# Mixture stage transposed, weights spread by TensorE, position network on 32 columns

### What is the reference?

```python
x = x + attn(cond_moe(x, g, ...))                 # mixture, then attention A
x = x + ffn(cond2(x, mask, ..., null_kv, ...))    # attention B, then two MoE loops

def cond_moe(x, g, wt, wg, w_gate, w_up, w_down, sw_gate, sw_up, sw_down):   # E=8, M=64, G=64
    scores = softmax((x @ wt.T + repeat(g @ wg.T, s)) / 2)
    topk_w, topk_idx = top_k(scores, 2)
    topk_w = topk_w / (topk_w.sum(-1, keepdims=True) + 1e-20)
    gp = leaky(einsum('th,ehm->etm', x, w_gate))
    up = einsum('th,ehm->etm', x, w_up)
    y_all = einsum('etm,emh->eth', gp * up, w_down)
    y = (y_all[topk_idx, arange(T)[:, None], :] * topk_w[..., None]).sum(1)
    return y + leaky(x @ sw_gate) * (x @ sw_up) @ sw_down

def rel_pos_bias(n, w0, b0, g0, w1, b1, g1, w2, b2):      # position network of attention B
    h = silu(ln(pos @ w0 + b0, g0))
    h = silu(ln(h @ w1 + b1, g1))
    return (h @ w2 + b2)[i - j + n - 1]

def cond2(x, ...):                                        # attention B, 16 heads of 64
    q = l2norm(ln(x, g_norm) @ Wq) * q_scale
    k = l2norm(concat(null_k, xn @ Wkv[:, :64])) * k_scale
    attn = softmax(mask(q @ k * 8 + rel_pos_bias))        # the second softmax
    return ln(attn @ v @ Wout, g_out)
```

### What does the change do?

The mixture's gate and up products are formed transposed (weights stationary, tokens as columns), and their results have the layout that the down products take. The routing weights are widened to 512 columns by VectorE and transposed by TensorE in four pieces. The position network works on 32 columns with features on partitions; its layer norms take squares from a second product. The identity, the centring matrix and the tie table are made by GpSimd, not loaded; rows that were loaded repeated 128 times come as one row and are spread by a product. `wqkv` has a transfer of its own, and `downs` is ahead of `main`. VectorE makes the high part of expert 3's weights; the low part of expert 2 moves to GpSimd, which does three splits ahead of its part of the second softmax (two before), and ScalarE makes the high part of expert 4 before the second query gain.

```diff
-WARM = {"start": 6, "rel_copy": 1, "h_gu": 1, "yT": 1, "kj": 0, "rel2": 1, "wout_c": 1, "b_prob": 0, 
-        "z0": 1, "z1": 0}
+WARM = {"start": 6, "gates": 3, "ups": 2}
...
+            sp.dma_start(pair_sb[:], pair).then_inc(d["pair"], 16)
             sp.dma_start(gates_sb[:], gates).then_inc(d["gates"], 16)
             sp.dma_start(ups_sb[:], ups).then_inc(d["ups"], 16)
+            sp.dma_start(downs_sb[:].rearrange("p u n -> p (u n)"), downs).then_inc(d["downs"], 16)
             sp.dma_start(main_sb[:], main).then_inc(d["main"], 16)
-            sp.dma_start(rel_in_sb[:], rel_in).then_inc(d["rel_in"], 16)
-            sp.dma_start(downs_sb[:].rearrange("p u n -> p (u n)"), downs).then_inc(d["downs"], 16)
-            sp.dma_start(rows_sb[:], rows).then_inc(d["rows"], 16)
+            sp.dma_start(wqkv_sb[:], w_qkv).then_inc(d["wqkv"], 16)
...
+            def rel_center(n):
+                pe.wait_ge(s["rel_a"], n + 1)
+                pe.matmul(ps[0:SEQ, 1, P:2 * P], rel_a[:], center[:], start=True, stop=True)
+                pe.matmul(ps[:, 1, SEQ:2 * SEQ], center[:], rel_a[:], start=True, stop=True).then_inc(s["rel_c_mm"], 1)
+            def rel_spread(n):
+                pe.wait_ge(s["rel_half"], n + 1)
+                pe.wait_ge(s["rel_g"], n + 1)
+                pe.matmul(ps[:, 1, 2 * SEQ:3 * SEQ], rel_stat[:, 3 * n + 2:3 * n + 3].broadcast_to([SEQ, P]),
+                          ident[0:SEQ, 0:SEQ], start=True, stop=True).then_inc(s["rel_half_mm"], 1)
             warm(WARM["start"], 7)
             pe.wait_ge(d["early"], 16)
             pe.matmul(ps[:, 0, 0:E], xT, early_at("wt"), start=True, stop=False)
-            pe.matmul(ps[:, 0, 0:E], early_at("condT", G), early_at("wg", G), start=False, stop=True).then_inc(s["logits"], 1)
+            warm(1, 7)
+            pe.wait_ge(s["cond"], 1)
+            pe.matmul(ps[:, 0, 0:E], cond_sb[:].rearrange("p b k -> p (b k)"), early_at("wg", G),
+                      start=False, stop=True).then_inc(s["logits"], 1)
+            warm(WARM["gates"], 7)
             pe.wait_ge(d["gates"], 16)
-            pe.matmul(ps[:, 4, :], xT, gates_sb[:, 0:GATE], start=True, stop=True).then_inc(s["gate_mm"], 1)
-            pe.matmul(ps[:, 5, 0:P], xT, gates_sb[:, GATE:], start=True, stop=True).then_inc(s["gate_mm"], 1)
+            for u in range(PAIRS):
+                mm = pe.matmul(ps[:, 4, u * P:(u + 1) * P], gates_sb[:, u * P:(u + 1) * P], xT, start=True, stop=True)
+            mm.then_inc(s["gate_mm"], 1)
+            pe.matmul(ps[:, 5, 0:P], gates_sb[:, GATE:], xT, start=True, stop=True).then_inc(s["gate_mm"], 1)
+            pe.wait_ge(d["pair"], 16)
+            pe.matmul(ps[:, 1, 0:SEQ], pair_at("rel_in"), pair_at("position")[:, 0:SEQ],
+                      start=True, stop=True).then_inc(s["rel_in_mm"], 1)
+            pe.wait_ge(s["made"], 3)
+            pe.wait_ge(s["rt_w"], 1)
+            for u in range(PAIRS):
+                mm = pe.transpose(ps[:, 6, u * P:(u + 1) * P],
+                                  w_wide[:, 2 * u:2 * u + 2, :].rearrange("p e m -> p (e m)"), ident[:])
+            mm.then_inc(s["spread_mm"], 1)
+            warm(WARM["ups"], 7)
             pe.wait_ge(d["ups"], 16)
-            pe.matmul(ps[:, 2, :], xT, ups_sb[:, 0:GATE], start=True, stop=True)
-            pe.matmul(ps[:, 3, 0:P], xT, ups_sb[:, GATE:], start=True, stop=True).then_inc(s["up_mm"], 1)
-            pe.wait_ge(d["main"], 16)
-            pe.wait_ge(d["rel_in"], 16)
-            pe.matmul(ps[:, 1, 0:P], rel_in_sb[:, 0:P], rel_in_sb[:, P:], start=True, stop=True).then_inc(s["rel_mm"], 1)
-            warm(WARM["rel_copy"], 7)
-            pe.wait_ge(s["rel_copy"], 1)
-            pe.matmul(ps[:, 1, 0:D], rel_a[:], center, start=True, stop=True).then_inc(s["rel_mm"], 1)
-            warm(WARM["h_gu"], 7)
-            pe.wait_ge(s["h_gu"], 1)
-            pe.wait_ge(s["gate_s"], 2)
-            pe.transpose(ps[:, 5, 0:P], h_a[:, GATE:], ident).then_inc(s["hT_mm"], 1)
+            pe.matmul(ps[:, 3, 0:P], ups_sb[:, GATE:], xT, start=True, stop=True).then_inc(s["up_mm"], 1)
             for half in range(2):
-                pe.wait_ge(s["h_w"], half + 1)
                 for i in range(2):
                     u = 2 * half + i
-                    mm = pe.transpose(ps[:, (0, 4)[half], i * P:(i + 1) * P], h_a[:, u * P:(u + 1) * P], ident)
-                mm.then_inc(s["hT_mm"], 1)
+                    mm = pe.matmul(ps[:, (2, 7)[half], i * P:(i + 1) * P], ups_sb[:, u * P:(u + 1) * P], xT, start=True, stop=True)
+                mm.then_inc(s["up_mm"], 1)
+            rel_center(0)
+            pe.wait_ge(s["gate_s"], 2)
+            pe.matmul(ps[:, 5, 0:ROW_W], pair_at("position"), pair_at("rows"), start=True, stop=True).then_inc(s["rows_mm"], 1)
             pe.wait_ge(d["downs"], 16)
             for n, u in enumerate((PAIRS, *range(PAIRS))):
-                pe.wait_ge(s["hT_a"], (1, 2, 2, 3, 3)[n])
-                mm = pe.matmul(ps[:, 2, 0:P], downs_sb[:, u, :], hT_a[:, u, :], start=(n == 0), stop=(n == PAIRS))
+                pe.wait_ge(s["h_up"], (1, 2, 2, 3, 3)[n])
+                mm = pe.matmul(ps[:, 0, 0:P], downs_sb[:, u, :], hT_a[:, u, :], start=(n == 0), stop=(n == PAIRS))
             mm.then_inc(s["yT_mm"], 1)
-            pe.wait_ge(s["rel_silu"], 1)
-            pe.transpose(ps[:, 1, 0:P], rel_c[:], ident).then_inc(s["rel_mm"], 1)
-            warm(WARM["yT"], 7)
-            pe.wait_ge(d["att"], 16)
+            pe.wait_ge(d["wqkv"], 16)
             pe.wait_ge(s["yT"], 1)
-            wqkv = att_at("wqkv")
+            wqkv = wqkv_sb
             pe.matmul(ps[:, 0, 0:P], wqkv[:, D:2 * D], yT[:], start=True, stop=True).then_inc(s["qk_mm"], 1)
             pe.matmul(ps[:, 3, 0:P], wqkv[:, 0:D], yT[:], start=True, stop=True).then_inc(s["qk_mm"], 1)
+            rel_spread(0)
...
-            pe.wait_ge(s["rel_copy"], 2)
-            pe.matmul(ps[:, 1, 0:P], main_at("rel_w1"), rel_a[:], start=True, stop=True).then_inc(s["rel_mm"], 1)
-            warm(WARM["kj"], 7)
...
-            pe.wait_ge(s["rel_copy"], 3)
-            pe.matmul(ps[:, 1, 0:D], rel_b[:], center, start=True, stop=True).then_inc(s["rel_mm"], 1)
+            pe.wait_ge(s["rel_silu"], 1)
+            pe.wait_ge(d["main"], 16)
+            pe.matmul(ps[:, 1, 0:SEQ], main_at("rel_w1"), rel_c[:, 0, :], start=True, stop=True).then_inc(s["rel_in_mm"], 1)
+            rel_center(1)
...
-            warm(WARM["rel2"], 2)
-            pe.wait_ge(s["rel_silu"], 2)
-            pe.transpose(ps[:, 1, 0:P], rel_c[:], ident).then_inc(s["rel_mm"], 1)
-            warm(WARM["wout_c"], 2)
+                if hp == 3:
+                    rel_spread(1)
...
+            pe.matmul(ps[:, 1, 0:CH], rel_c[:].rearrange("p b k -> p (b k)"), main_at("rel_w2"), start=True, stop=False)
+            pe.matmul(ps[:, 1, 0:CH], pair_at("position"), pair_at("b2"), start=False, stop=True).then_inc(s["rel_h_mm"], 1)
...
+            def rel_squares(n):
+                act.wait_ge(s["rel_c_mm"], n + 1)
+                act.activation(rel_sq[:], ps[0:SEQ, 1, P:2 * P], ACT.Square,
+                               accum_out=rel_stat[:, 3 * n:3 * n + 1]).then_inc(s["rel_ss"], 1)
+                copy(rel_g[:], ps[:, 1, SEQ:2 * SEQ], scale=early_at(("g0", "g1")[n])).then_inc(s["rel_g"], 1)
+            def rel_tanh(n):
+                act.wait_ge(s["rel_pre"], n + 1)
+                act.activation(rel_t[:], rel_b[:], ACT.Tanh).then_inc(s["rel_tanh"], 1)
+            act.wait_ge(s["rel_in_mm"], 1)
+            copy(rel_a[:], ps[:, 1, 0:SEQ]).then_inc(s["rel_a"], 1)
+            rel_squares(0)
+            act.wait_ge(s["rows_mm"], 1)
+            copy(rows_sb[:], ps[:, 5, 0:ROW_W]).then_inc(s["rows"], 1)
+            act.wait_ge(s["rows"], 1)
+            act.activation(scrap[:], row("null_k_row"), ACT.Square, accum_out=null_stat[:, 0:1]).then_inc(s["null_ss"], 1)
...
+            rel_tanh(0)
+            act.wait_ge(s["rel_in_mm"], 2)
+            act.activation(rel_a[:], ps[:, 1, 0:SEQ], ACT.Identity, bias=early_at("b1")).then_inc(s["rel_a"], 1)
+            rel_squares(1)
...
+            split_hi(4)
             query_gain(1)
-            split_hi(LOW_EARLY)
             exponential(0)
-            split_hi(LOW_EARLY + 1)
-            split_hi(LOW_EARLY + 2)
+            split_hi(5)
+            split_hi(6)
             exponential(1)
-            for e in range(LOW_EARLY + 3, E):
-                split_hi(e)
+            split_hi(7)
...
+            pool.memset(ones_f[:], 1.0).then_inc(s["made"], 1)
+            pool.memset(tie[:], 0.0).then_inc(s["made"], 1)
+            pool.memset(power[:], -0.5)
+            pool.wait_ge(s["made"], 2)
+            pool.affine_select(tie[:], tie[:], [[-1, E], [1, E]], ALU.is_ge, TIE, base=0, channel_multiplier=0).then_inc(s["tie"], 1)
+            link(pool.affine_select(ident[:], ones_f[:], [[-1, P]], ALU.is_equal, 0.0, base=0, channel_multiplier=1))
```

(120 more changed lines are left out.)

151 lines of the change are left out of this document (63 added, 88 removed).

### What does the profiler show before the change?

One profiled execution on the slowest core, in us unless ns is written; L12 is line 12 of the kernel. 1 busy time (PEld: TensorE's weight loads), 2 busy tenths in 40 slices (PEclk: granted clock), 3 DMA queues, 4 the chain that ended last, 5 costly groups with the idle time before them and its releaser, 6 DMA issues.

```text
span 67.4 us, 1612 instructions; the slowest of 8 cores (65.2 to 67.4 us)
## 1 busy us (share of the span) xinstructions
PE 60.0 (89%) x614; PEld 44.9 (67%) x614; DVE 38.2 (57%) x124; ACT 36.7 (54%) x98; POOL 17.3 (26%) x37
## 2 busy tenths in 40 slices
PE   5969799999995989958999898999999799999960
PEld 2254445896792768836334487788999687889950
DVE  0035445032889749569928413799962079999210
ACT  5110401444378996886972685778832538694300
POOL 2000050343659001500799932500000040000000
PEclk9999999999999999999559999999999999999999
DMA  0799999999999841000000000000000000000001
GB/s 0 190 155 232 296 289 307 332 331 284 265 281 310 272 198 54 0 5 15 0 0 0 0 0 0 0 0 10 0 0 0 0 0 0 0 0 0 10 0 39
DMA packets 3035, 6.53 MB, mean 97 GB/s; under 512 B 466, under 2 KB 852, under 8 KB 2900
## 3 DMA queue, kind: packets, MB, share of 16 engines
q1 hardware_dynamic: 3028, 6.43, 32.9%
HBM read 6.36 MB, written 0.07 MB: 95 GB/s over the span
## 4 chain that ended last, share of the span: by engine, by line
PE 71%; DMA 9%; ACT 6%; DVE 5%; issue 3%; SPq 1%; POOL 1%; POOLq 0%
PE ps L533 11%; DMA ups_sb<-in_ups 9%; PE ps L282 8%; PE ps L498 6%; PE ps L501 6%; PE ps L504 6%; PE ps L517 4%; PE ps L293 3%; PE ps L448 3%; PE ps L317 3%; PE ps L410 3%; ACT w_hi L603 2%; PE ps L377 1%; PE ps L439 1%; PE ps L526 1%
## 5 line engine op out<-in xcount | busy, mean ns | idle before, releaser
L282 PE MATMUL ps<-const-bfloat16-1.0 128*128 128x512 bf16 x27 | 10.8, 527 | 1.1 <-PEq L1162 0.8
L727 ACT ACTIVATE tanh_f<-ps,st_half_t 128x256 f32<-128x256 f32 x16 | 7.2, 470 | 1.7 <-PE ps L504 1.5
L771 POOL TENSOR_TENSOR w_lo<-w_sb,w_hi 128x512 fp32r<-128x512 f32 x5 | 6.4, 1302 | 4.3 <-ACT w_hi L603 4.3
L498 PE MATMUL ps<-w_hi,nT_hi 128*128 128x512 f32 x16 | 6.8, 426 | 0.7 <-ACT nT_hi L603 0.7
L1087 DVE SCALAR_TENSOR_TENSOR h_f<-ps,rt_w,a_f 128x256 f32<-128x256 f32 x16 | 6.9, 474 | 0.0
L282 PEld LDWEIGHTS ps<-const-bfloat16-1.0 128*128 128x128 bf16 x27 | 3.1, 125 | 5.3 <-issue 4.2
L501 PE MATMUL ps<-w_lo,nT_hi 128*128 128x512 f32 x16 | 6.5, 406 | 0.0
L504 PE MATMUL ps<-w_hi,nT_lo 128*128 128x512 f32 x16 | 6.0, 394 | 0.0
L603 ACT ACTIVATE hT_f<-ps 128x512 f32<-128x512 f32 (+1 forms) x8 | 4.4, 545 | 2.9 <-PE ps L517 1.9
L1082 DVE SCALAR_TENSOR_TENSOR a_f<-tanh_f,ps 128x256 f32<-128x256 f32 x16 | 5.9, 410 | 0.0
L603 ACT ACTIVATE w_hi<-w_sb 128x512 fp32r<-128x512 f32 x8 | 4.5, 618 | 0.0
(11 more groups left out here) (216 smaller groups left out, 122.6 us busy)
## 6 DMA issues: line engine op xcount, KB each, us to landing
w_sb<-in_w SPq DMA_DIRECT2D x8, 256.0 KB, 10.5
w_sb<-in_w SPq DMA_DIRECT2D x1, 1024.0 KB, 13.1
woutT_sb<-in_w_outT SPq DMA_DIRECT2D x1, 512.0 KB, 10.4
wq_sb<-in_w_q SPq DMA_DIRECT2D x1, 512.0 KB, 10.3
att_sb<-in_att SPq DMA_DIRECT2D x1, 384.0 KB, 8.6
gates_sb<-in_gates SPq DMA_DIRECT2D x1, 320.0 KB, 3.7
ups_sb<-in_ups SPq DMA_DIRECT2D x1, 320.0 KB, 6.2
downs_sb<-in_downs SPq DMA_DIRECT2D x1, 320.0 KB, 6.8
```

The source lines that it names most:

```text
L282: pe.matmul(ps[:, bank, :], ones[:, 0:P], ones, start=True, stop=True)
L498: pe.matmul(ps[:, GU_BANKS[e], :], nT_hi[:], w13_hi[:, e, :], start=True, stop=False)
L727: act.activation(tanh_f[:, e, :], ps[:, GU_BANKS[e], 0:F], ACT.Tanh, scale=st[l]["half_t"][:]).then_inc(s["tanh_f"], 1)
L771: pool.tensor_tensor(w13_lo[:, e, :], w13_sb[:, e, :], w13_hi[:, e, :].bitcast(F32), ALU.subtract).then_inc(s["w13_lo_late"], 1)
```

### How long did it take before?

| what | value |
| --- | --- |
| time, median of 3 runs | 71.05 us (69.91 to 73.25) |
| time of the profiled execution | 69.17 us |
| span of its slowest core (cores 65.2 to 67.4) | 67.4 us |
| mean granted TensorE clock of the cores | 0.923 to 1.0 |
| busy TensorE / VectorE / ScalarE / GpSimd | 60.0 / 38.2 / 36.7 / 17.3 us |
| granted TensorE clock, slowest core, 0 to 32 us | 1.00 |
| the same, 32.0 to 36.5 us | 0.62 |
| DMA, all inputs | 6.53 MB, busy until about 25 us |

### What happened to the run time?

The edit cost 4.9% of the run time.

The changed kernel takes 72.46 us (median of four runs, three of them between 72.33 and 72.47), the kernel before 70.48 us in as many. The ratio is 1.049 (95% interval 1.043 to 1.055): slower by about 5%, where 67.7 us had been forecast.

What follows compares the result with a forecast made beforehand. The prediction took the chain of waits to set the first stage's end, with TensorE's clock rate deciding the gain. It summed 71.05 - 3 (first stage) - 0.3 (second softmax) = 67.7 us, range 65.6 to 70.0.

Steps and rivals of the forecast that it cites:

- The step that failed first: Position network's second half and first softmax: claimed to keep their length, within 0.4 us.
- The first stage: Start until the mixture's last product, set by the chain of waits: claimed gain 3 us, weighed from about 4 and 1.
- the two cases: First stage: TensorE's rate rises several us earlier, gain about 4 us; without that, gain 1; weighed to 3.
- the worse case: First stage without the early rise of TensorE's rate to 2.4 GHz: gain of 1 us.
- smaller packed inputs bring the up weights 0.2 us earlier: Transfers ahead of the up weights: packed inputs shrink by some 90 KB, counted as 0.2 us.
- The second softmax: New order of splits removes VectorE's 1.32 us wait for GpSimd before its transpose; counted at 0.3 us.
- The term that I held against it: Second softmax: twelve fillers at 0.37 us each hold TensorE until 36.51 anyway, limiting the gain to 0.3 us.
- The rival that was named: First stage stays at 1.2 GHz, queue eats saving, busier start lengthens second softmax's low clock: 71 us; no separate chance.
- Its first two conditions: First stage: TensorE stays at 1.2 GHz throughout, and the added queue of transposes and fillers eats the saving.

### Why was the prediction wrong?

**The main cause.** The measured slowdown is a fall of TensorE's clock during and after the first softmax, on some core in every execution. The new order makes TensorE wait for the position network between the scores of attention A and the Wout products (attention B's output weights, centred), and leaves holes of 0.46, 0.46 and 0.38 us among small products: TensorE busy 1.54 and then 1.16 of 2 us, where the kernel before had 1.97 and 2.00 from its scores on. Of two cores that did the same work at the same moments, one kept 2.4 GHz and ended at 65.2 us; the other went to 1.2 GHz for 13.7 us and ended at 70.3. With eight fillers put into the holes, and nothing else changed, no core of 32 stayed low for so long (6 of 32 without them), and the kernel took 70.24 us instead of 72.46, 1.008 of the kernel before instead of 1.049. With the holes behind the scores closed by an earlier w1 product (the network's second layer, fed without the first half's activation) and no filler, 1 core of 48 stayed low (70.36 us). The five fillers that the change removes around these stages, taken out of the kernel before, cost nothing (69.39 beside 69.05 us). There TensorE had one hole of 1.11 us behind the Wout products and was busy only 0.97 and then 1.60 of 2 us, and the clock held. So the new order is shown to be the cause, and the busy share by itself is not; whether it is the holes or the small products between them stays open.
The Trainium skill, "TensorE: Matmul & The Clock Gate", section "What's actually happening", has the gate set by how busy TensorE has recently been, with the lower rate as the state at rest. By that rule, the trace agrees in part: all four cores of the changed kernel's profiled execution whose clock fell in mid-kernel lost it 1.0 to 2.1 us after the first maximum of the first softmax, right behind the thin stretch, and fillers there kept it up; but the other four cores passed the same stretch and kept the clock, and so did the thinner one of 0.97 us. The case that the page describes under "HAM oscillation — how this bites in real kernels" is a long wait for transfers; here no hole ahead of the fall was over 0.46 us, and the runs decide.

**The step that failed first: that position network and first softmax "keep their length, within 0.4 us".** It was a term put at nothing without a reason. From the first maximum of the first softmax to oT_b, the output of attention A, an undisturbed core took 6.7 us before and 8.4 after. VectorE's timeline of core 1 in the kernel before:

```profile
17.75 0.76 DVE L930 TENSOR_REDUCE b_max<-ps 128x16 f32<-128x256 f32 x2 [0.27 <-PE ps L343]
...
24.16 0.29 DVE L956 COPY oT_b<-ps 128x128 f32<-128x128 f32 x1 [0.86 <-PE ps L394]
```

and of core 1 in the changed kernel:

```profile
16.29 0.75 DVE L947 TENSOR_REDUCE b_max<-ps 128x16 f32<-128x256 f32 x2
...
19.75 0.19 DVE L893 TENSOR_TENSOR rel_b<-rel_g,ps 128x32 f32<-128x32 f32 x1 [2.05 <-PE ps L291]
...
24.35 0.29 DVE L971 COPY oT_b<-ps 128x128 f32<-128x128 f32 x1 [0.59 <-PE ps L401]
```

The network's steps did get shorter (0.19 instead of 0.35 us for rel_b), but the prediction did not place them. On core 3 the network's first half was done at 14.68 us before, 1.2 ahead of the mixture's result yT (15.84); in the changed kernel it is done at 14.9, and yT already at 12.50. So the stage that became faster now waits for the network. VectorE's wait of 2.05 us is the sign of it and not the path: with the two sums of the softmax moved ahead of that wait, oT_b came no earlier (8.4 us). The path is TensorE's order: the w1 product waits for the first half, the Wout products stand behind it, and the softmax's transposes behind them. With the w1 product ahead of the scores, yT to oT_b took 9.8 us instead of 10.7 (9.0 before), so 0.9 of the 1.7 us came back; where the rest lies is not shown.

**The first stage: the direction was right, the size depends on the core.** The forecast was 4 us if TensorE's rate rises early, 1 if not, weighed to 3. In the profiled executions yT ended at 13.0 to 15.8 us before (median 15.2) and at 12.0 to 16.4 after (median 13.3). Quick cores won; core 5, which stayed at 1.2 GHz until about 13.5 us, won nothing (16.36 us after; the latest core had 15.84 before). The gate weights landed 1.6 us later on it (6.48 us, against 4.88 on that core of the kernel before), so the gate products ended at 9.0 instead of 7.4, and with four transposes (1.04 us) and two fillers (0.85 us) ahead of them the up products began at 11.3 us, where the prediction had counted 9.0. Weighing the two cases was the wrong sum as well: the time is that of the slowest core of eight, so the worse case had to be taken. This fits the changed kernel with eight fillers, whose clock held and which still did not come out ahead (70.24 beside 69.05 us): in two of its four executions the last core ended at 68.8 and 69.1 us with a clock of 1.00. In a run with fillers and the early w1 product, the core that ended last so (68.6 us) was one that had stayed at 1.2 GHz through most of the mixture, with yT at 16.05 us.

**That smaller packed inputs bring the up weights 0.2 us earlier.** They did not: the up weights landed at 6.8 to 8.2 us after and at 6.8 to 8.1 before, and the gate weights, at 5.4 to 6.8 us after and 4.1 to 5.8 before, came later. With the small transfer of paired rows moved behind the gate weights these landed at 4.2 to 5.9 us, and the time stayed at 72.31, with 15 of 32 cores low for long.

**The second softmax: counted at 0.3 us, it gave about 0.** The wait of 1.32 us for GpSimd did go. The term that I held against it, that twelve fillers keep TensorE until later anyway, did not bind: with the clock at 1.00 they took 2.80 us. In its place came a wait that was not foreseen. From the end of the first c_inv (the reciprocal of the softmax's sums) to the start of VectorE's normalisation the path shrank from 3.12 us (before, core 3) to 1.93 (after, core 5), but the normalisation then took 1.51 us instead of 0.46. It started at 38.78 us, just behind the start of one of GpSimd's weight splits of 1.27 us, and ended 0.29 us behind the end of that split; in the kernel before it met the last 0.17 us of a split and ended 0.29 us behind it too. The split that follows takes 1.45 us in both kernels. All eight cores of both profiled executions show the same (0.45 to 0.46 us before, 1.51 to 1.52 after). From the end of the first c_inv to the end of the last transpose it is 4.06 and 3.92 us, and the feed-forward starts at 39.69 before and 39.70 after on core 1 of the two kernels. That the two engines block each other is read from the traces alone; no run took the split away.
The Trainium skill, "SBUF — State Buffer", section "Who interferes with whom", states that a VectorE instruction with two SBUF inputs and a GpSimd instruction that reads SBUF contend for a shared port pair, and that this is an exclusive lock. By that rule, the trace agrees: both have two SBUF inputs here, and the normalisation ends only behind the split's end, by 0.29 us in both kernels.

**The rival that was named.** It put the long stretch of low clock into the second softmax, drawn there by a busier start, at 71 us. Its first two conditions held on core 5, which stayed at 1.2 GHz through most of the mixture and gained nothing there. A longer stay at the low clock did come too; place and reason were not those. It came in the first softmax, behind the holes of the new order, not from a busier start. The low stretch that the kernel before showed in its second softmax was no guide to where the next one would be.

### What carries over to other kernels?

When work is taken off TensorE, or small products are put behind another engine's result, lay the new holes side by side on its timeline, also holes of under half a microsecond, and look at the granted clock of every core behind them: the busy share alone did not tell here, and on eight cores one long stay at the low clock on one core is the time of the kernel. Before a wait is filled with nothing, put ready work there (here the Wout products); fillers do it too where a hole is real, and where it is not they lengthen the path (7.9 us instead of 7.2 with three of them). Take the gain of a stage from the core that ends last, and place the other chains anew once one of them has moved.

### What did the runs show of the hardware that was not expected?

- Two cores with the same program and, from 6 us on, the same moments to within 0.03 us parted at 16.3 us: one at 2.4 GHz, one at 1.2 GHz for 13.7 us. The stays at low clock came in two lengths there, 3.4 us (cores 0, 5 and 6) and 13.7 us (core 3). Why one core fell and the other did not, and why a stay was long or short, stays open.
- In the kernel before without the five fillers, TensorE was busy 0.97 and then 1.60 of 2 us with one hole of 1.11 us, and the clock held; in the changed kernel it fell behind 1.54 and 1.16 of 2 us. The busy share was not what parted the two.
- On a core at low clock in the first stage the record of the granted clock reads 1.00 while the same filler takes 0.43 us instead of 0.21. The duration of a known instruction is the safer witness.
- A normalisation of 128x264 elements on VectorE took 1.51 us when it started with one of GpSimd's splits of 1.27 us, and 0.46 where it met only the last 0.17 us of one; both ended 0.29 us behind the split.
